# First layer of the experts: from a three-pass split product to plain float32

## The edit

The split of the first layer goes: weights stay as loaded, the rows of a block are one float32 copy on ScalarE, and each 128 inputs take one plain matmul, as in the second layer. ScalarE's rounding of the weights and VectorE's subtractions, of weights and rows, are gone; TensorE waits for the weights' DMA itself. The first layer's bias matmul and everything behind the hidden values stay.

```diff
-                    if last:
-                        for e in ROUNDED_AT.get(p, ()):
-                            experts.round_piece(act, e)
...
-                    if last and unit == f"o{PAIRS - 1}":
-                        for e in range(0, 7):
-                            experts.rest_piece(ve, e)
...
-        self.W1 = Split(Region(nc, "e_", shared.middle, shared.outputs_at), raw, "w1", [P, NE, KT, HID], from_raw=True)
+        self.W1 = raw.tensor("w1", [P, NE, KT, HID])
...
-        self.xbT = Split(over_outputs, over_outputs, "xbT", [P, 2, KT, P])
+        self.xbT = over_outputs.tensor("xbT", [P, 2, KT, P])
...
-                pe.wait_ge(x_lo, b + 1)
+                pe.wait_ge(x_made, b + 1)
...
-                    pe.wait_ge(weights.w1_lo, NE)
+                    for n in range(2):
+                        pe.wait_ge(weights.loaded[n], 16 * weights.together)
...
                 for kt in range(KT):
-                    mm = split_product(nc, to, xbT, W1, lambda t, kt=kt: t[:, b % 2, kt, :],
-                                       lambda t, kt=kt: of_expert(t, e, kt), False, kt == KT - 1)
+                    mm = multiply(nc, to, xbT[:, b % 2, kt, :], of_expert(W1, e, kt), False, kt == KT - 1)
...
-                nc.scalar.activation(flat(xbT.hi[:, b % 2]), xps[:, 0, 0:D], ACT.Copy).then_inc(x_hi, 1)
+                nc.scalar.activation(flat(xbT[:, b % 2]), xps[:, 0, 0:D], ACT.Copy).then_inc(x_made, 1)
...
-            def rows_rest(b):
-                ve.wait_ge(x_hi, b + 1)
-                dve.tensor_tensor(flat(xbT.lo[:, b % 2]), xps[:, 0, 0:D], flat(xbT.hi[:, b % 2]).bitcast(F32),
-                                  ALU.subtract).then_inc(x_lo, 1)
...
-            weights.rest_piece(ve, 7)
-            rows_rest(0)
             last_element["add_residual"]()
-            rows_rest(1)
             last_element["normalise"]()
```

More of the change, by code:

```diff
@@ L1372, in route_exponentials @@
                 nc.scalar.activation(router.exps[:], router.shifted[:], ACT.Exp).then_inc(router.e_made, 1)
-            ROUNDED_AT = {PAIRS - 3: range(0, 2), PAIRS - 2: range(2, 4), PAIRS - 1: range(4, 5)}
             def step(n):
@@ L1398, in step @@
                             route_exponentials(n - 1)
-                    if last:
-                        for e in ROUNDED_AT.get(p, ()):
-                            experts.round_piece(act, e)
                 for unit in end_units(n):
                     copy_unit(n, unit)
-                    if last and unit == f"o{PAIRS - 1}":
-                        for e in range(5, 8):
-                            experts.round_piece(act, e)
             for unit in INPUTS:
@@ L1845, in __init__ @@
         raw = Region(nc, "e_", shared.late, shared.end)
-        self.W1 = Split(Region(nc, "e_", shared.middle, shared.outputs_at), raw, "w1", [P, NE, KT, HID], from_raw=True)
+        self.W1 = raw.tensor("w1", [P, NE, KT, HID])
         self.W2 = raw.tensor("w2", [P, NE, HT, D])
-        self.pieces = [(w1[e].rearrange("(k p) h -> p k h", p=P), self.W1.raw[:, e]) for e in range(NE)]
+        self.pieces = [(w1[e].rearrange("(k p) h -> p k h", p=P), self.W1[:, e]) for e in range(NE)]
         self.pieces += [(w2[e].rearrange("(k p) c -> p k c", p=P), self.W2[:, e]) for e in range(NE)]
@@ L1852, in __init__ @@
         self.loaded = [sems.enter_context(nc.semaphore(f"e_w_loaded{n}")) for n in range(len(self.pieces) // self.together)]
-        self.w_hi = sems.enter_context(nc.semaphore("e_w_hi"))
-        self.w1_lo = sems.enter_context(nc.semaphore("e_w1_lo"))
         over_outputs = Region(nc, "e_", shared.start + OVER_HEADS, shared.start + 2 * OVER_HEADS)
-        self.xbT = Split(over_outputs, over_outputs, "xbT", [P, 2, KT, P])
+        self.xbT = over_outputs.tensor("xbT", [P, 2, KT, P])
         self.h_f = over_outputs.tensor("h_f", [P, 2, HID])
@@ L1895, in load @@
             sp.dma_start(to, src).then_inc(self.loaded[n // self.together], 16)
[L1897 to L1903, removed]
 def experts_pass(nc, block, sems, shared, weights, router, last_element, x, out, w_shape):
@@ L1964, in experts_pass @@
         xb_loaded, bias_loaded = weights.xb_loaded, weights.bias_loaded
-        x_ps = sem("x_ps"); x_hi = sem("x_hi"); x_lo = sem("x_lo")
+        x_ps = sem("x_ps"); x_made = sem("x_made")
         h_ps = sem("h_ps"); h_made = sem("h_made"); t_ps = sem("t_ps"); hT_made = sem("hT_made")
@@ L2041, in block_rows @@
                 if b >= 1:
-                    pe.wait_ge(x_lo, b)
+                    pe.wait_ge(x_made, b)
                 for kt in range(KT):
@@ L2195, in run @@
                     late = b + 2 in (EARLY, EARLY + 1)
-                    if b + 2 < BLOCKS and not late:
-                        rows_rest(b + 2)
                     if b < BLOCKS:
@@ L2200, in run @@
                     read_results(b - 1)
-                    if late:
-                        rows_rest(b + 2)
                     for do in between.get(b, ()):
                         do()
-            weights.rest_piece(ve, 7)
-            rows_rest(0)
             last_element["add_residual"]()
-            rows_rest(1)
             last_element["normalise"]()
@@ L2213, in _ @@
             last_element["choice"]()
-            rows_rest(2)
             last_element["blocks"]()
```

## The program it belongs to

```python
logits = xf @ gate_w + gate_b
probs = jax.nn.softmax(logits, axis=-1)
gates, expert_idx = jax.lax.top_k(probs, K)                    # K = 2 of E = 8
h = jax.nn.relu(jnp.einsum('nc,ech->neh', xf, w1) + b1)        # 256 -> 512
expert_out = jnp.einsum('neh,ehc->nec', h, w2) + b2            # 512 -> 256
onehot = jax.nn.one_hot(expert_idx, E, dtype=xf.dtype)
weights = jnp.einsum('nk,nke->ne', gates, onehot)
out = jnp.einsum('ne,nec->nc', weights, expert_out)
```

## The kernel as it stood

| what | value |
|---|---|
| median of 3 runs (lowest, highest) | 507.33 us (496.04, 508.87) |
| profiled execution, its own time | 497.73 us |
| its span on the slowest core | 496.0 us (other cores from 489.8) |
| TensorE busy (PE) | 411.6 us, 83% |
| VectorE busy (DVE) | 329.2 us, 66% |
| ScalarE busy (ACT) | 205.2 us, 41% |
| GpSimd busy (POOL) | 164.4 us, 33% |

### Profiler output for the unedited kernel

The page is one execution under the profiler, slowest core; times in us unless marked ns, Lnnn a source line. Parts: engine busy times, 40 slices in busy tenths (PEclk is TensorE's granted clock), DMA queues, the critical chain, the costliest instruction groups (busy, mean ns, idle before and its releaser), DMA issues.

```text
span 496.0 us, 8174 instructions; the slowest of 8 cores (489.8 to 496.0 us)
## 1 busy us (share of the span) xinstructions
PE 411.6 (83%) x2678; PEld 327.5 (66%) x2678; DVE 329.2 (66%) x840; ACT 205.2 (41%) x545; POOL 164.4 (33%) x276
## 2 busy tenths in 40 slices
PE   4279999978698999998999889985867799999900
PEld 3155767555596789866987669763745588888700
DVE  0978888986467845889297955889768355433344
ACT  5304143435248851784258631877312122222003
POOL 5300202010204520345125441446633655444312
PEclk9779899989699999999999999999689999999965
DMA  5743253424030001100110010499210222321052
GB/s 169 213 106 118 71 156 89 133 71 148 23 78 2 0 1 47 44 8 27 55 37 9 1 45 1 118 283 325 82 38 28 83 64 86 129 61 45 8 169 85
DMA packets 36484, 40.35 MB, mean 81 GB/s; under 512 B 4979, under 2 KB 31860, under 8 KB 36441
## 3 DMA queue, kind: packets, MB, share of 16 engines
q1 hardware_dynamic: 33468, 32.46, 22.6%
q0 software_dynamic: 2976, 7.38, 4.6%
HBM read 25.60 MB, written 11.47 MB: 75 GB/s over the span
## 4 chain that ended last, share of the span: by engine, by line
PE 49%; DVE 17%; ACT 4%; issue 3%; POOL 3%; DMA 3%; another core or an unknown queue 1%; SPq 0%; DVEq 0%; POOLq 0%; ACTq 0%
PE e_yps L68 7%; PE c_ring L61 6%; PE c_ring L62 5%; PE c_ring L63 5%; PE c_score L1179 4%; PE c_ring L1214 3%; PE c_ring L1202 3%; PE e_hps L63 2%; PE e_hps L62 2%; PE e_hps L61 2%; DVE c_top L1438 2%; PE e_tps L2074 2%; ACT c_E L1365 1%; PE g_grp L462 1%
## 5 line engine op out<-in xcount | busy, mean ns | idle before, releaser
L1100 POOL TENSOR_SCALAR c_E<-c_E,c_recip 128x256 f32<-128x256 f32 x128 | 59.0, 479 | 76.6 <-DVE c_recip L1444 76.6
L1365 ACT ACTIVATE c_E<-c_score,c_bias 128x256 f32<-128x256 f32 x128 | 58.9, 481 | 0.0
L68 PE MATMUL e_yps<-e_w,e_hT 128*128 x184 | 43.5, 379 | 0.0
L1202 PE MATMUL c_ring<-s_ident,c_E 128*128 128x128 f32 x256 | 35.9, 280 | 7.5 <-POOL c_E L1100 5.9
L1438 DVE TENSOR_REDUCE c_top<-c_score 128x4 f32<-128x1024 f32 x32 | 39.1, 1220 | 3.4 <-PE c_score L1179 3.1
L1202 PEld LDWEIGHTS c_ring<-s_ident,c_E 128*128 128x128 f32 x256 | 27.9, 142 | 16.8 <-POOL c_E L1100 11.6
L1214 PE MATMUL c_ring<-c_PT,c_V 128*64 128x256 f32 x256 | 34.9, 398 | 4.2 <-issue 3.5
L2002 POOL DMA_INDIRECT expert_shares<-e_y_sb,e_xb x23 | 24.5, 1067 | 39.3 <-DVE e_y_sb L2191 37.6
L68 PEld LDWEIGHTS e_yps<-e_w,e_hT 128*128 128x128 f32 x184 | 33.2, 190 | 3.9
L462 PE MATMUL g_grp<-g_level_x,g_level_k 128*128 128x256 f32 x128 | 31.3, 396 | 2.8 <-issue 2.8
L462 PEld LDWEIGHTS g_grp<-g_level_x,g_level_k 128*128 128x128 f32 x128 | 25.3, 200 | 9.5 <-issue 5.9
(11 more groups left out here) (265 smaller groups left out, 1159.0 us busy)
## 6 DMA issues: line engine op xcount, KB each, us to landing
e_w_raw<-in_L_ffn_w_dram SPq DMA_DIRECT2D x8, 512.0 KB, 10.6
e_w<-in_L_ffn_w_dram SPq DMA_DIRECT2D x8, 512.0 KB, 14.5
dispatched_rows<-s_unfilled SPq DMA_DIRECT2D x1, 3036.0 KB, 16.0
c_wkv_raw<-in_L_xattn_w_kv_dram SPq DMA_DIRECT2D x4, 512.0 KB, 5.7
e_share<-expert_shares SPq DMA_DIRECT2D x8, 256.0 KB, 5.0
g_level_x<-g_level_q SPq DMA_DIRECT2D x16, 96.0 KB, 2.3
g_x_in<-in_x_dram SPq DMA_DIRECT2D x4, 256.0 KB, 7.1
g_base_x<-g_base_f SPq DMA_DIRECT2D x16, 64.0 KB, 2.1
```

The source lines that it names most:

```text
L68: return nc.tensor.matmul(out, w, m, start=first, stop=last, skip_group_check=True)
L1100: ins = nc.gpsimd.tensor_scalar(e, e, recip[:, p % 4, j, tt:tt + 1], 1.0, ALU.mult, ALU.mult)
L1202: mm = nc.tensor.transpose(to[:, m * P:m * P + P], E[:, p % 4, j, tt, st * P:st * P + P], ident[:])
L1365: ins = nc.scalar.activation(E[:, p % 4, j, tt, :], score[:, 2 * (p % 2) + j, tt, :], ACT.Exp, bias=bias[:, p % 4, j, tt:tt + 1], scale=SCALE,
```

## Expected

TensorE was taken to set the pace, busy for all 10.00 us from 430 to 440. 5.6 us more in the blocks, less about 3 from an earlier start, gave about 2.5 over the median before: 509.5 us, range 496 to 514.

## Timing with the edit

Change in run time: +0.76%.

| what | before | after |
|---|---|---|
| median of 42 runs (lowest) | 498.93 us (496.04) | 502.54 us (499.44) |
| profiled execution | 497.73 us | 503.07 us |

The ratio of after to before is 1.0076, 95% interval 1.0057 to 1.0094: 0.76% slower, about 3.8 us. It leaves out the executions in a slower state, known by a longer time and a lower mean clock on part of the chip; by their times, two of the first three runs of before belong to it, so that their median of 507.33 us lies 8 us above the median of all 42.

The account below looks back on a forecast made before the run.

Parts of the forecast that it names:

- The price of the product: Experts' first layer on TensorE: two plain matmuls 1.73 us against 1.4; 0.33 us more per block, 5.6 over 17 blocks.
- The work taken off VectorE and ScalarE in the steady stretch: Steady blocks: dropping VectorE's subtraction and ScalarE's rounding buys nothing, as TensorE sets the pace.
- The earlier start of about 3 us: Ahead of the steady blocks: two faster gathers, no last subtractions, one fewer step to TensorE; about 3 us earlier.
- The level: Whole kernel: 509.5 us, the median before plus 2.5; runs before spread from 496.0 to 508.9.
- The feared stall on loads of the stationary operand: TensorE, 17 blocks: four unhidden float32 loads of 0.19 us each add 12.9 us, about 522; slower by over 2%: 0.06.

## Looking back

### Why the prediction named the right cause and missed the size

**The main cause.** The change is slower because the plain float32 product costs TensorE more than the three single passes it replaces: 1.72 us per block against 1.39. TensorE is busy without a gap there, so a block takes 4.43 instead of 4.09 us, and the steady stretch of the experts (from the transpose of the sixth block's hidden values to the last results) 77.15 instead of 72.03 us (medians of the eight cores). With only the product changed and the splitting kept, the stretch was also 77.15 us and the whole 1.32% slower than before; with three passes on unsplit data it was 72.01 us and the whole 0.22% faster, an interval that includes no change.

**The price of the product: right.** The forecast read the price off the second layer, already plain: eight instructions of 256 columns in 1.73 us, so 0.43 us for one instruction of 512 columns, and 0.33 us more per block. Measured: 0.43, and 0.33 to 0.34. It counted 17 blocks and 5.6 us; the steady stretch holds 16 first-layer products and has grown by 5.1 us.
The page "FP8 and Floating Point Precision" of the Trainium skill, section "TensorE Precision Notes", says that true FP32 takes four passes through the array; the trace comes close to it, with 0.86 us for a matmul of 512 columns, 3.7 times the 0.23 of one `float32r` pass.

**The work taken off VectorE and ScalarE in the steady stretch: right.** It bought nothing there. The steady step went by the product alone, 4.43 us with the splitting kept or gone, and 4.09 us with three passes either way.

**The earlier start of about 3 us: the term that was mis-sized.** The forecast had the steady stretch start about 3 us earlier, as slow gathers, the last subtractions and a step between two engines go away. It started 1.0 us earlier, counted from the end of cross attention. The mechanism was there: from the first of the five early gathers to the end of the clearing of the bias rows behind them, GpSimd took 11.2 us before, 11.1 with the splitting kept, and 8.9 in both kernels without it, and the first hidden product began 2.1 us earlier after the change. What the forecast left out is the path from that product to the steady stretch, on which the traces show three more steps (medians of the cores):

- The first product runs at a granted clock of 0.50; on the slowest core it and its bias took 4.0 us against 3.0 before. The last element's routing matmuls are issued behind it, and GpSimd's dispatch of that element, which follows from them, came only 1.4 us earlier. A cheap product would not have saved this: with three passes on unsplit data the first product began 3.2 us earlier than before, and the dispatch still came only 1.4 to 1.5 us earlier. On five of its eight cores the routing waited for VectorE's normalised rows instead, which were there 6.2 us after the end of cross attention.
- From that dispatch to the next gather GpSimd took about 8 us in every kernel (8.1 before, 7.9 after), and the gathered rows arrived 1.6 us earlier after the change. TensorE was ready for them earlier still and waited 2.5 us, against 1.75 before.
- From there to the steady stretch lie two blocks: at least 6.85 us with the plain product, 6.2 with three passes. Behind the wait the granted clock fell on three of the eight cores after the change, the slowest among them, and there the two blocks took 8.5 to 8.6 us; before they took 6.2 to 7.9. With three passes on unsplit data the clock fell on six cores, which took 7.9 us; on the other two the steady stretch started 3.1 to 3.2 us earlier than the median before, as much as was forecast.

So 3 us became 1.0. By these medians the whole is 5.1 us more in the steady stretch, less 1.0 before it and less 0.5 in the tail behind it, which no run explains: 3.6 us more, where all the executions gave 3.8. The forecast had 5.6 less 3. These steps are read from the traces, of one profiled execution of each kernel; besides the product and the splitting, no run changed one of them.

The page "SBUF — State Buffer" of the Trainium skill, section "SBUF: two separate sides", describes a port pair that a GpSimd operation and some VectorE operations, among them those with two inputs in SBUF against a GpSimd operation that reads SBUF, hold in turn, one blocking the other. Gathers of 1.76 to 1.99 us beside the subtractions and 1.00 without, on the slowest core, agree with contention of that kind; that the port is the reason is argued here, no run tried it apart.

**The level: wrong.** The forecast of 509.5 us took the median of the three runs at hand, 507.33, and added 2.5, which makes 509.8. Over 42 runs before has a median of 498.93 us, after 502.54. The lowest of the three, 496.04, and the profiled execution at 497.73 were the better base; 498.93 and 2.5 would have given 501.4.

**The feared stall on loads of the stationary operand: did not come.** The forecast's strongest way to be slower was that these loads would stop being hidden in plain float32, 12.9 us in all. TensorE is busy for all of the ten microseconds from 430 to 440, and the four instructions take exactly four times 0.43 us.

**Left open.** Why the clock fell behind the wait for gathered rows on some cores and not on others was not tried, nor what shortened the tail by 0.5 us. By the ratios to the kernel before, taking the splitting away was worth more beside the plain product (from 1.32% slower to 0.76%) than beside three passes (0.22% faster), but the intervals are too wide to tell them apart.

### What to carry to other kernels

Where TensorE has no idle time, count its passes: here three `float32r` passes of a split product took 0.69 us for 512 columns, one plain float32 product 0.86, and the work saved on VectorE and ScalarE returned nothing in that stretch. Read the price of the new form from a place where the kernel already uses it, scaled by columns. And follow a head start to the place where it should count: here the next waits, for normalised rows and for gathered rows, took most of it back.

### What was not expected of the hardware

A wait for gathered rows can cost twice. Before, TensorE of the slowest core waited 1.70 us for them, and the granted clock of the window around it was 1.00 (first a row of the timeline, then the window, columns as in the windows above):

```profile
390.64 0.44 PE L2044 MATMUL e_xps<-s_ident,e_xb 128*128 128x128 f32 x2 [1.70 <-DMA e_xb<-dispatched_rows,o_block_rows]
387.00:394.00 7.00, 4.65 (x25) 3.53 (x23) 1.31 (x3) 0.68 (x2) 3.50 (x4) 1.00 0.27 81
```

After the change it waited 2.27 us, until 387.78 us, and the clock was lower in the window behind that wait:

```profile
387.78 0.44 PE L2023 MATMUL e_xps<-s_ident,e_xb 128*128 128x128 f32 x2 [2.27 <-DMA e_xb<-dispatched_rows,o_block_rows]
384.00:388.00 4.00, 1.73 (x10) 1.20 (x9) 0.81 (x2) 0.00 (x0) 3.19 (x4) 1.00 0.30 101
388.00:392.00 4.00, 4.00 (x15) 3.28 (x14) 0.01 (x1) 0.39 (x1) 2.63 (x3) 0.57 0.39 111
```

The chain of waits after shows what it cost:

```profile
388.22 0.78 PE e_tps L2053 x4
388.99 0.21 PE e_yps L2065
389.21 2.96 PE e_yps L68 x8
...
396.51 0.44 PE e_tps L2053 x4
397.06 1.73 PE e_yps L68 x8
```

At a granted clock of 0.57 the same second layer takes 2.96 us where it takes 1.73 a block later: 1.2 us more, and 0.34 for the transposes, beside the wait itself.

Behind this wait the clock fell on one of the eight cores before (waits of 1.66 to 1.96 us), on three after (2.27 to 2.96), on six with three passes on unsplit data (3.05 to 3.59), and on none with the plain product and the splitting kept (1.35 to 1.71). The length of the wait does not decide it alone: after the change the clock fell behind 2.27 us on one core and not behind 2.60 on another.
